# An adaLN, FFN and mixture-of-experts kernel: gated recurrence computed in logarithms, weight high halves on ScalarE, 39 routed tiles

## What was changed

It has four parts. The reciprocals on VectorE and the products on GpSimd that normalized the gates are replaced: VectorE makes the gate sum s and f + EPS s, ScalarE takes both logarithms and writes 1/s as exp(-ln s), scans add up ln f - ln s forwards and backwards, and ScalarE takes the exponentials. Blocks of the recurrence come in the order of feature half first, then token block, and the last block's matmuls move behind the first logits. The high halves of all weights are written by ScalarE (before, the shared expert's by GpSimd and the routed experts' by VectorE). The routed tiles are 39 in place of 40, of which the last four follow the loop, unrolled.

```diff
-JT = TOPK * TOK // P + E
+JT = TOPK * TOK // P + E - 1
...
-STEP_UNITS = {2: range(0, 3), 3: range(3, 6), 4: range(6, UNITS)}
+HIGH_STEPS = {2: ((), (0,), (1,)), 3: ((2,), (3,), (4,)), 4: ((5,), (6,), (7,))}
+LOW_STEPS = {2: ((), (), (0,)), 3: ((1,), (2,), (3,)), 4: ((4,), (5,), (6, 7))}
...
+def rec_at(n):
+    batch, r = divmod(n, DC * HALVES)
+    c, half = divmod(r, HALVES)
+    return batch * HALVES + half, c
...
+LOGS, EXPS = 1, 3
+SCANS = (2, 3)
+TERMS = (4, 5)
...
@@ gpsimd
-            for n in range(1, NB * DC + 1):
-                b, c = divmod(n - 1, DC)
-                t = slice(b * BLK, (b + 1) * BLK)
-                pool.wait_ge(inv_ready, n)
-                G.tensor_tensor(fgate[:, c, t], fgate[:, c, t], gsum(b, c), ALU.mult).then_inc(rec_step, 1)
-                G.tensor_tensor(igate[:, c, t], igate[:, c, t], gsum(b, c), ALU.mult).then_inc(rec_step, 1)
-                pool.wait_ge(rec_step, 2 * n - 1)
-                G.tensor_scalar(fgate[:, c, t], fgate[:, c, t], EPS, 1.0, ALU.add, ALU.mult).then_inc(decay_ready, 1)
-                pool.wait_ge(rec_step, 2 * n)
-                G.tensor_tensor(igate[:, c, t], igate[:, c, t], cand[:, c, t], ALU.mult).then_inc(info_ready, 1)
-                if 2 <= n <= 4:
-                    shared_high(((0, 1), (2, 3), range(4, UNITS))[n - 2])
+            def times_inverse(batch, c):
+                m = batch * DC + c
+                t = slice(batch * SEQ, (batch + 1) * SEQ)
+                pool.wait_ge(scaled, HALVES * (m + 1))
+                pool.wait_ge(inv_ready, m + 1)
+                G.tensor_tensor(cand[:, c, t], cand[:, c, t], igate[:, c, t], ALU.mult).then_inc(info_ready, 1)
...
@@ scalar
+            def logs(batch, c):
+                t = slice(batch * SEQ, (batch + 1) * SEQ)
+                act.wait_ge(sums_done, HALVES * (batch * DC + c + 1))
+                A(fgate[:, c, t], fgate[:, c, t], ACT.Ln)
+                A(gsum_whole(batch, c), gsum_whole(batch, c), ACT.Ln).then_inc(logs_ready, 1)
+            def inverse(batch, c):
...
+                A(igate[:, c, t], gsum_whole(batch, c), ACT.Exp, scale=-1.0).then_inc(inv_ready, 1)
+            def exps(batch, c):
...
+                act.wait_ge(logs_run, 2 * m + 1)
+                A(hT[:, c, t], hT[:, c, t], ACT.Exp).then_inc(exps_ready, 1)
+                act.wait_ge(logs_run, 2 * m + 2)
+                A(fgate[:, c, t], fgate[:, c, t], ACT.Exp).then_inc(exps_ready, 1)
+            def weight_high(slot, v, units):
+                act.wait_ge(wscale_ready, v + 1)
+                for n in units:
+                    src, hi, _ = unit_views(slot, n)
+                    act.wait_ge(low_done, v * UNITS + (n + 1))
+                    A(hi, src, ACT.Copy, scale=wscale[:, n % 2:n % 2 + 1]).then_inc(high_done, 1)
...
+            for n in range(2):
+                gates(n)
+                drain_x1r(n)
+            weight_high(SHARED_SLOT, 0, (0,))
+            logs(0, 0)
+            gates(2)
+            drain_x1r(2)
+            weight_high(SHARED_SLOT, 0, (1,))
+            inverse(0, 0)
+            gates(3)
+            drain_x1r(3)
+            logs(0, 1)
+            exps(0, 0)
+            inverse(0, 1)
+            weight_high(SHARED_SLOT, 0, (2,))
+            gates(4)
+            drain_x1r(4)
+            weight_high(SHARED_SLOT, 0, (3,))
+            exps(0, 1)
+            weight_high(SHARED_SLOT, 0, (4, 5))
+            for n in (5, 6):
+                gates(n)
+                drain_x1r(n)
+            weight_high(SHARED_SLOT, 0, (6, 7))
             drain_rows(0)
+            gates(7)
+            drain_x1r(7)
             drain_rows(4)
...
@@ scalar, shared tiles
+                if k == LOGS:
+                    for c in range(DC):
+                        logs(1, c)
+                    for c in range(DC):
+                        inverse(1, c)
+                if k == EXPS:
+                    for c in range(DC):
+                        exps(1, c)
...
@@ vector
-            def invert_sum(b, c):
-                V.reciprocal(gsum(b, c), gsum(b, c)).then_inc(inv_ready, 1)
...
+            def run_logs(batch, c):
...
+                V.tensor_tensor_scan(hT[:, c, t], fgate[:, c, t], gsum_whole(batch, c), 0.0, ALU.add, ALU.subtract)\
+                    .then_inc(logs_run, 1)
...
+            def sum_terms(batch, c):
...
+                then(V.tensor_tensor(i, i, fgate[:, c, t], ALU.mult))
+                then(V.tensor_tensor_scan(fgate[:, c, t], i, i, 0.0, ALU.add, ALU.bypass))
+                V.scalar_tensor_tensor(hT[:, c, t], hT[:, c, t], cond[:, c, batch:batch + 1], fgate[:, c, t], ALU.mult,
+                                       ALU.add).then_inc(hid_ready, 1)
...
-                if k < 4:
-                    add_gates(2 + k // 2, k % 2)
-                elif k < 6:
-                    recur_first(1, k - 4)
+                for n in SUMS.get(k, ()):
+                    add_gates(n)
+                if k in SCANS:
+                    run_logs(1, SCANS.index(k))
...
@@ tensor
+            for n in range(NB * DC - 1):
+                recurrence(n)
+            pe.wait_ge(gates_done, NB * DC - 1)
             pe.wait_ge(hid_ready, DC)
             turn_rows(0)
             logits(0)
+            recurrence(NB * DC - 1)
+            pe.wait_ge(gates_done, NB * DC)
+            pe.wait_ge(x1r_ready, T)
             pe.wait_ge(rows_raw, 4)
             turn_rows(4)
```

More of the change, by code:

```diff
@@ L58 @@
 LAST = (KT - 1) // RING
-assert 1 + ROUTED * RING == T and 1 + LAST * RING == KT
+END = KT - 1 - LAST * RING
+assert 1 + ROUTED * RING == T and 0 < END < RING
 ROW = D + 4
 INV, WGT, DST = D, D + 1, D + 2
-SLOTS = (JT + 1) * P
+SLOTS = JT * P
 OUTR = TOK + P
@@ L290, in adaln_ffn_moe @@
         gates_done = sem("gates_done")
+        sums_done = sem("sums_done")
+        logs_ready = sem("logs_ready")
         inv_ready = sem("inv_ready")
[L292 removed]
+        scaled = sem("scaled")
         info_ready = sem("info_ready")
[L294 to L295 removed]
+        logs_run = sem("logs_run")
+        exps_ready = sem("exps_ready")
         hid_ready = sem("hid_ready")
@@ L417, in _ @@
                     load_x(g * RING + u, u)
[L418 to L421, removed]
+            for j in range(JT - JT % RING, JT):
+                sp.wait_ge(xT_ready, T + j - RING + 1)
+                sp.wait_ge(meta_ready, T + j - RING + 1)
+                load_x(j, j % RING)
             sp.wait_ge(added, 16 * (KT + 2))
@@ L494, in _ @@
             full_max(0)
[L496 to L501, removed]
-            for n in range(1, NB * DC + 1):
-                b, c = divmod(n - 1, DC)
-                t = slice(b * BLK, (b + 1) * BLK)
-                pool.wait_ge(inv_ready, n)
-                G.tensor_tensor(fgate[:, c, t], fgate[:, c, t], gsum(b, c), ALU.mult).then_inc(rec_step, 1)
-                G.tensor_tensor(igate[:, c, t], igate[:, c, t], gsum(b, c), ALU.mult).then_inc(rec_step, 1)
-                pool.wait_ge(rec_step, 2 * n - 1)
-                G.tensor_scalar(fgate[:, c, t], fgate[:, c, t], EPS, 1.0, ALU.add, ALU.mult).then_inc(decay_ready, 1)
-                pool.wait_ge(rec_step, 2 * n)
-                G.tensor_tensor(igate[:, c, t], igate[:, c, t], cand[:, c, t], ALU.mult).then_inc(info_ready, 1)
-                if 2 <= n <= 4:
-                    shared_high(((0, 1), (2, 3), range(4, UNITS))[n - 2])
+            def times_inverse(batch, c):
[4 more added lines that the diff above has]
+                G.tensor_tensor(cand[:, c, t], cand[:, c, t], igate[:, c, t], ALU.mult).then_inc(info_ready, 1)
+            for batch in range(BATCH):
+                for c in range(DC):
+                    m = batch * DC + c
+                    for n in (HALVES * m + 1, HALVES * m + 2):
+                        b, _ = rec_at(n - 1)
+                        t = slice(b * BLK, (b + 1) * BLK)
+                        pool.wait_ge(gates_done, n)
+                        G.tensor_tensor(cand[:, c, t], cand[:, c, t], igate[:, c, t], ALU.mult).then_inc(scaled, 1)
+                    if batch == 0:
+                        times_inverse(batch, c)
             def add(i, u):
@@ L559, in _ @@
                             full_max(q + (FIRST_LATE - ROUTED + 1))
-            for i in range(KT - 2, KT):
+            for i in range(KT - END - 2, KT):
                 add(i, i % RING)
@@ L616, in gates, with drain_x1r @@
                 A(cand[:, c, t], bank(a + 2), ACT.Identity, bias=b_rec[:, 2, c:c + 1]).then_inc(gates_done, 1)
-            for n in range(NB * DC):
-                gates(n)
+            def drain_x1r(n):
                 for t in (2 * n, 2 * n + 1):
@@ L670, in norm_h, with high_step @@
                     .then_inc(hn_ready, 1)
+            def high_step(e, step, place):
+                if step >= 2 and HIGH_STEPS[step][place]:
+                    weight_high(e, e + 1, HIGH_STEPS[step][place])
             drain_x(0)
@@ L677, in _ @@
                 drain_x(k + 1)
```

(152 more changed lines are left out.)

77 lines of the change are left out of this document (43 added, 34 removed).

## What the kernel has to compute

```python
forget_gate = sigmoid(einsum('bsd,hd->bsh', x, W_f) + b_f)
input_gate = sigmoid(einsum('bsd,hd->bsh', x, W_i) + b_i)
gate_sum = forget_gate + input_gate + EPS
forget_norm = forget_gate / gate_sum
input_norm = input_gate / gate_sum
new_info = input_norm * (einsum('bsd,hd->bsh', x, W_h) + b_h)
log_cumprod = cumsum(log(forget_norm + EPS), axis=1)
padded = concatenate([zeros, log_cumprod], axis=1)
scaling = exp(log_cumprod[:, -1:, :] - padded[:, :-1, :])
hidden = cumsum(scaling * new_info, axis=1) + exp(log_cumprod) * initial_hidden[:, None, :]

def swiglu(x, gate_up, down):          # inner width I = 938
    g, u = split(einsum('bsd,fd->bsf', x, gate_up), 2)
    return einsum('bsi,di->bsd', silu(g) * u, down)
out = swiglu(hidden, shared_gate_up, shared_down)
top_p, sel = top_k(softmax(hidden @ gate_weight.T), 2)   # top_p normalized to sum 1
for e in range(8):
    out = out + cw[..., e:e + 1] * swiglu(hidden, experts_gate_up[e], experts_down[e])
return x + out
```

## Where the time went without the edit

| | before |
|---|---|
| time, median of 3 runs | 710.6 us (708.73 to 710.79) |
| profiled execution, its own time | 712.73 us |
| its span | 711.0 us |
| mean granted TensorE clock | 0.938 |
| TensorE matmuls busy | 625.3 us (88%) |
| VectorE busy | 531.0 us (75%) |
| ScalarE busy | 398.3 us (56%) |
| GpSimd busy | 217.8 us (31%) |
| chain that ended last | TensorE 55%, VectorE 20%, GpSimd 10%, issue 7%, DMA 5%, ScalarE 2% |

### One profiled run, no edit

The page is one execution under the profiler, slowest core; times in us unless marked ns, Lnnn a source line. Parts: engine busy times, 40 slices in busy tenths (PEclk is TensorE's granted clock), DMA queues, the critical chain, the costliest instruction groups (busy, mean ns, idle before and its releaser), DMA issues.

```text
span 711.0 us, 12837 instructions
## 1 busy us (share of the span) xinstructions
PE 625.3 (88%) x3790; PEld 393.6 (55%) x3791; DVE 531.0 (75%) x1057; ACT 398.3 (56%) x593; POOL 217.8 (31%) x237
## 2 busy tenths in 40 slices
PE   5696989928997698799299999999999999999985
PEld 2342434406564565466166666666666666666653
DVE  2898988698798969889257979787887978633340
ACT  2698924411663254556065666666666666666661
POOL 2060004931267301477613222222222222211221
PEclk9898999975999689999599999999999999999997
DMA  8980023100001541122582634211121121111111
GB/s 292 369 285 0 1 90 123 45 30 1 1 1 15 179 179 15 46 91 69 153 316 46 205 72 155 37 30 30 30 37 30 30 37 30 30 30 30 15 15 23
DMA packets 26556, 57.09 MB, mean 80 GB/s; under 512 B 3072, under 2 KB 22784, under 8 KB 25120
## 3 DMA queue, kind: packets, MB, share of 16 engines
q1 hardware_dynamic: 16864, 45.01, 17.9%
q0 software_dynamic: 9664, 11.74, 10.5%
HBM read 37.45 MB, written 19.29 MB: 80 GB/s over the span
## 4 chain that ended last, share of the span: by engine, by line
PE 55%; DVE 20%; POOL 10%; issue 7%; DMA 5%; ACT 2%; POOLq 0%; DVEq 0%; SPq 0%; ACTq 0%
PE ps L1287 26%; PE ps L1310 13%; PE ps L1321 5%; POOL moved_rows L552 5%; PE ps L1210 4%; DMA out_rows<-yb,idx 4%; PE ps L1184 2%; PE ps L1261 2%; DVE weight_slots L912 2%; DVE weight_slots L829 2%; DVE weight_slots L901 2%; DVE h_T L1088 1%; DVE weight_slots L920 1%; DVE weight_slots L825 1%; DVE work L1065 1%
## 5 line engine op out<-in xcount | busy, mean ns | idle before, releaser
L1287 PE MATMUL ps<-weight_slots,xT 128*128 (+1 forms) x1344 | 281.8, 365 | 4.8 <-ACT xT L658 2.4
L1287 PEld LDWEIGHTS ps<-weight_slots,xT 128*128 128x128 f16 x1344 | 131.4, 98 | 135.9 <-issue 6.1
L524 POOL DMA_INDIRECT out_rows<-yb,idx x56 | 94.3, 1683 | 310.0 <-ACT yb L654 230.8
L1310 PE MATMUL ps<-weight_slots,h_T 128*128 (+1 forms) x1176 | 146.2, 282 | 16.2 <-DVE h_T L1091 16.2
L1310 PEld LDWEIGHTS ps<-weight_slots,h_T 128*128 128x128 f16 x1176 | 115.8, 101 | 34.9 <-DVE h_T L1091 11.2
L1065 DVE TENSOR_TENSOR work<-work,ps 128x938 f32<-128x938 f32 x56 | 63.0, 1124 | 62.7 <-PE ps L1287 59.0
L649 ACT ACTIVATE work<-work 128x938 f32<-128x938 f32 x56 | 55.2, 986 | 61.4 <-DVE work L1065 61.4
L1088 DVE TENSOR_TENSOR h_T<-ps,h_T 128x896 f16<-128x896 f32 x56 | 60.8, 1085 | 28.6 <-ACT h_T L662 27.5
L658 ACT ACTIVATE xT<-ps 128x512 f16<-128x512 f16 x57 | 34.0, 597 | 81.7 <-PE ps L1278 79.7
L851 DVE SCALAR_TENSOR_TENSOR weight_slots<-weight_slots,wscale (+2 forms) x63 | 65.2, 1037 | 11.0 <-POOL weight_slots L501 4.3
L662 ACT ACTIVATE h_T<-ps 128x1024 f16<-128x1024 f32 x56 | 57.3, 1023 | 19.0 <-PE ps L1321 18.0
(11 more groups left out here) (193 smaller groups left out, 713.3 us busy)
## 6 DMA issues: line engine op xcount, KB each, us to landing
weight_slots<-in_experts SPq DMA_DIRECT2D x9, 2900.0 KB, 10.6
moved_rows<-weight_slots SPq DMA_DIRECT2D x1, 5330.0 KB, 30.3
xin<-moved_rows SPq DMA_DIRECT2D x41, 130.0 KB, 2.1
weight_slots<-in_x_t SPq DMA_DIRECT2D x4, 512.0 KB, 7.3
out_rows<-work SPq DMA_DIRECT2D x16, 128.0 KB, 1.8
weight_slots<-in_w_in_t SPq DMA_DIRECT2D x1, 1024.0 KB, 10.4
weight_slots<-in_w_out SPq DMA_DIRECT2D x1, 1024.0 KB, 11.0
out_rows<-yb,idx POOLq DMA_INDIRECT x56, 3.8
```

What stands on the lines that cost most here:

```text
L524: G.indirect_dma_start(out, bass.IndirectOffsetOnAxis(ap=idx[:, u:u + 1], axis=0), yb[:, u, :], None, compute_op=ALU.add).then_inc(added, 16)
L1287: ins = M(bank(2 * which + b, 0, HALF), xT[:, part, c, :], Wh[:, bass.ds(at + (a + low * I + b * HALF), HALF)], start=(c == 0 and part == ...
L1310: M(bank(6, 0, D), h_T[:, part, c, :], Wh[:, bass.ds(at + (a + low * DU), D)], start=(c == 0 and part == 0 and low == 0), stop=False)
```

## A guess before measuring

It took three limits: TensorE in routed tiles, ScalarE's ordered stream and table loads before tile 0, and VectorE beside shared tiles and routing. Terms -8.3 + 2 + 2 - 3 = -7.3 us, with 1 us more about -8, gave 702 us, range 692 to 710.

## Measured

Faster: a run takes 0.7% less time than it did.

| | before | after |
|---|---|---|
| median | 712.05 us (708.53 to 715.11, 13 runs) | 706.9 us (704.69 to 707.87, 13 runs) |
| profiled execution, its own time | 712.73 us | 704.69 us |
| its span | 711.0 us | 702.9 us |

The ratio after to before is 0.993 with a 95% interval of 0.9908 to 0.9951: 5 us faster. The two profiled executions differ by more, 8.1 us in span, because the one of before lies above the median of its first runs and the one of after is the fastest of its 13.

What follows compares the result with a forecast made beforehand.

Steps and rivals of the forecast that it cites:

- One tile less saves 8.3 us, and the unrolled tail costs nothing: Routed tiles: taking one of 40 away saves 8.3 us, the only sure term; unrolling the last four costs nothing.
- The hidden states come 4 us earlier but the last block behind the logits makes tile 0 late, +2 us: First recurrence to shared tile 0: hidden states some 4 us earlier, but the moved last block starts tile 0 about 2 us later.
- The second recurrence loses 14 us beside the shared tiles in place of 12, +2 us: Second recurrence beside shared tiles: VectorE's 12.1 us loss goes, ScalarE's passes and loads bring 14 us, net +2 us.
- ScalarE's part: Behind shared tiles 1 and 3: ScalarE's passes and table loads take some 10.5 and 7 us, slack hiding 2 to 3 each.
- Less work for VectorE around tile 8 gains 3 us: Around tile 8: VectorE, left with one low half, gains about 3 us, moving scatter and routed tiles forward.
- The late experts' high halves: Beside the late experts: these writes fill ScalarE's idle third and should not hold TensorE.
- 1 us more for shorter waits beside tiles 0 to 3: Shared tiles 0 to 3: shorter waits beside them save 1 us more.

## Afterwards

### Why the prediction was right in direction and wrong in size

I forecast 702 us, 8.6 us below the 710.6 known then, and the kernel came out 5 us faster (ratio 0.993). The change has three parts that were timed: one routed tile less, the routed experts' high halves on ScalarE, and the recurrence in logarithms, with its new order of blocks and the shared expert's high halves on ScalarE. The main cause of the gain is the removed routed tile: alone, in the kernel before, it gives a ratio of 0.9919, and its trace is 9.7 us shorter between tile 16 and the last. The high halves on ScalarE give 3 to 5 us more: both together ran at 699.59 us, ratio 0.986. The main cause of the shortfall is the recurrence in logarithms: the whole change ran at 706.9 and 706.12 us (ratios 0.993 and 0.9912), so that the recurrence and what came with it gives back 4 to 5 us by the ratios and 6 to 7 by the traces, about half of what the other two parts earned.

Step by step:

- "One tile less saves 8.3 us, and the unrolled tail costs nothing." Right by the trace: tiles keep their 8.3 us period, one is gone, and the tail is no longer. Another 1.4 us went from a single tile beside the expert loads, for which no cause was found. The timed ratio gives 5.8 us, with an interval from 3.6 to 8.0.
- "The hidden states come 4 us earlier but the last block behind the logits makes tile 0 late, +2 us." Right in net, +2.8 us by the trace. But only the sum was right: rows turned 6.6 us earlier, and the block behind the logits cost more than its 5.3 us. It ran at 7.56 us, at a mean granted clock of 0.71, and the next rows waited 2.09 us for its gates. With the block put back ahead of the logits alone, tile 0 came 5.6 us earlier and the kernel took 703.23 us.
- "The second recurrence loses 14 us beside the shared tiles in place of 12, +2 us." This is the step that failed: the term was mis-sized. From tile 0 to tile 6 it took 65.05 us against 59.20, +5.9 us. ScalarE's part was nearly right: I had 10.5 and 7 us less 2 to 3 us of slack each, 11.5 to 13.5 us together, and the two intervals with its passes and five table loads took 8.4 and 4.6 us more than the 8.16 of an undisturbed tile (16.58 and 12.76 us), 13.0 together. What I had left out, at almost nothing, are VectorE's own new passes: the gate sums, scans and sums of terms beside the other tiles. The other four intervals took 6.69, 9.84, 9.60 and 9.59 us against 6.00 and three times 8.16 us without these passes, which is 5.2 us more. That VectorE sets them, and not TensorE's clock, is shown for the interval from tile 4 to 5 by the kernel whose second sequence has no table loads: the group of 24 matmuls in it took 4.98 us there and 7.80 in the changed kernel, and the interval 9.60 us in both. From tile 2 to 3 the trace alone says so: the group ended at 214.79 us, and the product had to wait until 217.02, when a scan of 4.86 us ended on VectorE. In the kernel without table loads the whole stretch took 57.92 us, 7.1 less, so the five loads of 1.28 us (6.4 us) are nearly all that ScalarE's functions cost beyond plain passes.
- "Less work for VectorE around tile 8 gains 3 us." Right in size: 3.3 to 3.8 us between tiles 6 and 16, shown by the high halves added alone and taken away alone. From the product of tile 7 to that of tile 16 the three kernels with these high halves on VectorE take 104.4 to 104.5 us and the five with them on ScalarE 101.1 to 101.7. Only part of it is what I gave as the reason: counted from tile 7's product the scatter starts 1.1 to 1.4 us earlier, and then itself takes 1.6 to 2.0 us less. The late experts' high halves cost nothing measurable, as forecast.
- "1 us more for shorter waits beside tiles 0 to 3." Wrong: even the two intervals there that are clear of ScalarE's blocks, from tile 0 to 1 and from 2 to 3, were 0.7 and 1.7 us longer.
- Not forecast at all: from tile 6 to tile 7, where the second logits are, the changed kernel took 15.44 us at a mean granted clock of 0.78, and the kernel before 17.15 us at 0.62. And the tail was 1.7 us shorter, as the last 21 matmuls took 2.48 us in place of 3.92.

By stretches the two profiles differ by 2.8 + 5.9 - 5.2 - 9.8 - 1.7 = -8.0 us, close to the forecast sum. The medians differ by 5.1. That the sum comes so close is luck: the second recurrence's 4 us too much were met by 1.5 us more than the tile's 8.3 and by two times 1.7 us of clock. These 3.4 us are no saved work. With the same instructions from tile 6 on, the kernel with the last block ahead of the logits took 17.10 us from tile 6 to 7, and it and the kernel without table loads took 23.7 and 23.5 us in the tail, like the kernel before. The executions of the kernel before are spread over 6.6 us and those of the changed one over 3.2, and the profiled one of after is the fastest of them; whether these clock terms are the 3 us between traces and medians has not been seen, since only profiled executions have a trace. The size of single parts is therefore certain to 2 us or so.

The form of the trade is the likely reason why moving work helped so little, though no run spreads the passes out. VectorE gave up eight reciprocals of 3.35 us each, but in the tiles where the recurrence runs ScalarE, which also stands in each tile's own chain (silu, sum, norm), does its new passes in one block between two tiles. The high halves came in pieces of 0.7 to 1.1 us and cost nothing measurable; logarithms, inverses and their loads came as 9.8 us at once, and TensorE idled 7.91 us. VectorE, too, was not free of the recurrence: its scans and sums still made four tiles longer.

The Trainium skill, page "ScalarE: Activation LUTs", section "Table sets: the hidden batching unit", says to batch calls by table set, and has logarithm and exponential in one set. The trace agrees on the cost of not batching (five loads of 1.28 us beside the shared tiles), but not on the set: a load stands between the logarithms and the exponential, at 201.44 us. The measurement decides here. By the page, that one load could go; no run here shows it.

### What to carry to other kernels

When a new load on one engine is priced, price what stays on the other as well: here ScalarE's blocks were right to 1 us and VectorE's passes were missing. A stall of TensorE can make the matmuls behind it slower (idle times of 4 to 8 us, and the next group took 7.2 to 7.8 us in place of 5), but ask what ends the interval before counting it: with the group back at 4.98 us the interval was still 9.60 us. Before giving work to an engine with idle time, look at how the pieces fall into its order within one tile, not at its share of the span. And when a change has several parts, time them apart: here two parts together were 4 to 5 us faster than all three by the ratios.

### What was not expected of the hardware

The lower clock falls differently on the same work. The stretch from tile 6 to tile 7, with the second logits in float32 and the same 76 or 77 matmuls, took 15.44 us at a mean granted clock of 0.78 in the changed kernel and its repeat, 17.10 us at 0.70 with the last block ahead of the logits, 18.06 us at 0.62 without table loads, and 17.15 us at 0.62 in the kernel before. In these kernels it starts at different times and after different idle times of TensorE; which of the two decides is not shown. The tail shows the same: its last 21 matmuls took 3.92 us in the profile of before and 2.48 us in that of after. The kernels without table loads and with the block ahead of the logits, whose work there is that of the changed kernel, took 3.96 and 3.91 us for these 21.

A scan by VectorE of 128x1024 float32 took 2.27 to 2.29 us beside the other shared tiles and 4.86 us at 212.23, beside a GpSimd product of the same size that ran from 212.00 for 2.94 us. It was 4.85 to 4.86 us at this place in all five kernels with the new recurrence. No run takes the product away, so that it is the cause is not shown.
